# Two calls moved in a hand-written engine order: the input transposes ahead of the projection on TensorE, the probability transpose ahead of the second norm on VectorE

## The chip, the cores and the metric

The kernel runs on one core of a Trainium2 chip. The metric is the device time of one execution in microseconds; the kernel before was executed three times and the median counts. The trace used here is of one execution of the kernel before, taken by the hardware profiler. Engine names: TensorE is PE (PEld for its weight loads), VectorE is DVE, ScalarE is ACT, GpSimd is POOL, and SP is the engine that issues most of the DMAs.

## The reference, cut to what matters

The input x is 8 x 256 x 256 x 64, all in float32. Layer 0 is a shifted-window transformer block with 4 x 4 windows and 4 heads of 16 channels. Layer 1 is a Fourier layer along the first spatial axis.

```python
q, k, v = split(xw @ qkv_w.T + qkv_b)                  # xw: x, rolled and cut into windows of 16 tokens
attn = normalize(q) @ normalize(k).T * scale + bias    # 16 x 16 per window and head
a = softmax(attn) @ v @ proj_w.T + proj_b
x = x + layernorm(a, norm1_g, norm1_b)
h = gelu(x @ fc1_w.T + fc1_b) @ fc2_w.T + fc2_b
x = x + layernorm(h, norm2_g, norm2_b)
trend = moving_average(x, 25)                          # layer 1
ys = einsum("bmnc,cmk->bknc", rfft(x - trend)[:, :128], w_real + 1j * w_imag)
out = trend + irfft(pad(ys))
```

## The kernel before, in words

There are three stages. The first mixes the Fourier matrices with the weights and writes them to `mix`. The second is layer 0; it writes `y` and takes most of the time. The third multiplies `y`, channel by channel, with the mixed matrices. The change touches the second stage alone.

Layer 0 cuts its input into 512 groups. One group is four rows of the image, 1024 tokens, laid out as 128 partitions x 512 columns. The groups go through a software pipeline that is eleven steps deep: in step s each engine works on group s (`i0`), s-1 (`i1`), up to s-11, each at another point of the computation. Each engine has its own `step` function, a fixed list of calls, which is its program order; `over_groups` repeats it (unrolled 2 times on PE, 4 on ACT, 8 on DVE and POOL). An engine executes its list strictly in that order, and every call first waits for the semaphores of its producers and of the last readers of the buffer that it overwrites (`need`, `after`). SP has its own list (`turn`, `load_x`, `store_y`).

The order of one step, with the lines by which the profile names the calls:

- PE: `first_layer` twice (L595), `weighted` (L551), `scores` (L531), `project` (L563), `turn_x` (L492), `second_layer` twice (L607), `project_qk` (L502), `project_v` (L512), `variances` (L579, L583).
- ACT: `keep_o` (L698), first `gelu` (L730), `square1` (L704), second `gelu` (L730), `keep_x` (L674), a table load (L737), `square2` (L710), `log_norm` (L679), `root_norm` (L686), `exponent` (L692), `log_norms` (L716), `root_norms` (L724), a table load (L744).
- DVE: `regroup_x` (L855), `normed1` (L913), `add1` (L922), `normed2` (L928), `gain2` (L934), `turn_prob` (L907), `sum_squares` (L862), `bias` (L879), `maximum` (L888), `turn_k` (L868), `turn_q` (L874), `qk_out` (L840), `v_out` (L849), `sum_prob` (L894), `invert` (L901).
- POOL: `divide` (L1043), `square` (L991), `expand_v` (L1005), `clamp` (L998), `add2` (L1054), `shift` (L1037), `scale_norm` (L1013), `norm_k` (L1019), `norm_q` (L1028).
- SP: `load_x` (L341), `copy_x` (L346), `copy_x1` (L351), `swap_halves` (L364), `spread_p` (L358), `spread_k` (L371), and every second step `store_y` (L377).

The dependencies around the two moved calls:

- `turn_x(i0)` transposes the group's input into a PSUM bank that has two names, `XT` and `PV`. `weighted(i6)` has just filled this bank, and `keep_o(i6)` on ACT copies it out. So `turn_x` waits for `keep_o` of the same step. `keep_x` on ACT reads the transposed input, but stands behind the second `gelu`.
- `project(i7)` reads what `keep_o` copied out a step earlier, and overwrites a bank that `add1(i8)` reads in this step, so it waits for `add1`. `square1(i7)` on ACT waits for `project`; the second `gelu` stands behind it.
- `second_layer(i9, 0, ...)` waits for the first `gelu` and for `gain2(i10)`, which reads the bank that it overwrites. `second_layer(i9, 1, ...)` waits for the second `gelu`.
- `turn_prob(i5)` waits for `divide(i5)` on POOL and for `weighted(i6)` on PE. `spread_p` on SP sends its result on for the next step's `weighted`, and stands in the SP list behind `swap_halves`, which waits for `square1`.

Of the kernel before, what the change touches and what calls it, by code (L numbers as in the profile page):

```python
# [83 lines left out]
def swin_then_fourier(nc, x, qkv_wt, qkv_b, v_b, proj_wt, proj_b, logit_scale, cpb_w1t, cpb_b1, cpb_w2t,  # L84
# [11 lines left out]
    with ExitStack() as ctx:  # L96
# [125 lines left out]
        def there(g):  # L222

            return not isinstance(g.base, int) or 0 <= g.base + g.off < G

        def need(eng, s, g, per=1):

            if there(g):
                assert isinstance(g.base, int) or PEEL + g.off >= 0
                eng.wait_ge(s, g.base * per + (g.off + 1) * per)  # L230

        def need_norms(eng, s, g, h):

            if there(g) or there(h):
                eng.wait_ge(s, h.base + (h.off + 3))

        def after(eng, *users):

            for s, g in users:
                if there(g):  # L240
                    need(eng, s, g)
                    return

        def settled(eng):

            eng.sem_inc(passed, 1)

        def before(g, n=1):
            return Group(g.base, g.off - n)

        def need_slot(eng, s, g, n, loads=1):

            if there(g):
                r, per = ring(g, n), 16 * loads // n
                eng.wait_ge(s[r], g.base * per + (g.off - r + n) * per)

        def ring(g, n):

            return (g.off + (g.base if isinstance(g.base, int) else 0)) % n
# [11 lines left out]
        def ago(s, k):  # L271
            return [Group(s, k - d) for d in range(LAG + 2)]
# [153 lines left out]
        def _(pe):  # L426
# [57 lines left out]
            def step(s, k):  # L484
                i0, i1, i2, i3, i4, i5, i6, i7, i8, i9, i10, i11 = ago(s, k)

                def turn_x(g):
                    if there(g):
                        need_slot(pe, x_in, g, 2, 2)
                        after(pe, (oT_sb, i6), (xT_sb, before(g)))  # L490
                        for p in range(4):
                            ins = pe.transpose(XT.rearrange("p (x r j e) -> p r x e j", x=N, r=4, e=2)[:, p],  # L492
                                               xin[ring(g, 2)][:, p, :], ident)
                        ins.then_inc(xT_ps, 1)
# [22 lines left out]
                def scores(g):  # L517
                    if there(g):
                        need(pe, qT_sb, g)
                        need(pe, kTx_in, g, 16 * 4)  # L520
                        if there(i8) or there(i10):
                            need_norms(pe, l12_sb, i8, i10)
                        else:
                            need(pe, biased, before(g))
                        settled(pe)
                        sv = SB.rearrange("p (q a c m e) -> p q a c m e", q=2, a=2, c=4, e=2)
                        for a in range(2):
                            for q in range(2):
                                for e in range(2):
                                    for p in range(4):  # L530
                                        ins = mm(sv[32 * p:32 * p + 32, q, a, :, :, e], qT[:, a * 4 + p, q, e:64:2],  # L531
                                                 kTx[:, :, a * 4 + p, q, e:32:2], start=True, stop=True,
                                                 tile_position=(0, 32 * p))
                        ins.then_inc(S_ps, 1)

                def weighted(g):
                    if there(g):
                        need(pe, pTx_in, g, 16 * 4)
                        need(pe, v0_sb, g)
                        need(pe, v1_sb, g)  # L540
                        if there(i8) or there(i10):
                            need_norms(pe, l12_sb, i8, i10)
                        else:
                            need(pe, oT_sb, before(g))
                            need(pe, xT_sb, i1)
                        settled(pe)
                        ov = PV.rearrange("p (a s c n) -> p a s c n", a=2, s=4, c=4)
                        for a in range(2):
                            for c in range(4):
                                for h in range(HEADS):  # L550
                                    ins = mm(ov[32 * h:32 * h + 32, a, :, c, :], vexp[:, a * 4 + c, h, :, :],  # L551
                                             pTx[:, :, h // 2, a * 4 + c, h % 2, :], start=True, stop=True,
                                             tile_position=(0, 32 * h))
                        ins.then_inc(pv_ps, 1)

                def project(g):
                    if there(g):
                        need(pe, oT_sb, g)
                        need(pe, x1_sb, before(g))
                        d1 = D1.rearrange("p (x e) -> p x e", e=2)  # L560
                        for e in range(2):
                            for a in range(2):
                                ins = mm(d1[a * C:a * C + C, :, e], wpe[:, e, :], oT[ring(g, 2)][:, a * 256:(a + 1) * 256],  # L563
                                         start=True, stop=True, tile_position=(0, a * C))
                        ins.then_inc(proj_ps, 1)
# [33 lines left out]
                def second_layer(g, kk, done):  # L599
                    if there(g):  # L600
                        if kk == 0:
                            need(pe, gelu0, g)
                            need(pe, yg_sb, before(g))
                        else:
                            need(pe, gelu1, g)
                        for a in range(2):
                            ins = mm(H2[a * C:a * C + C, :], w2[:, kk, :], hT[kk][:, a, :],  # L607
                                     start=(kk == 0), stop=(kk == 1), tile_position=(0, a * C))
                        ins.then_inc(done, 1)
# [2 lines left out]
                first_layer(i9, 1, MB, fc1b_ps)  # L612
                weighted(i6)
                scores(i4)
                project(i7)
                turn_x(i0)
                second_layer(i9, 0, fc2a_ps)
                second_layer(i9, 1, fc2b_ps)
                project_qk(i1)
# [1 line left out]
                variances(i7, i9)  # L621

            over_groups(pe, step, 2)


# [147 lines left out]
        def _(dve):  # L773
# [59 lines left out]
            def step(s, k):  # L833
                i0, i1, i2, i3, i4, i5, i6, i7, i8, i9, i10, i11 = ago(s, k)
# [68 lines left out]
                def turn_prob(g):  # L903
                    if there(g):
                        need(dve, probs, g)
                        need(dve, pv_ps, before(g))
                        dve.transpose(pT, prob[ring(g, 2)]).then_inc(pT_sb, 1)  # L907

                def normed1(g):
                    if there(g):  # L910
                        need_norms(dve, r12_sb, i8, i10)
                        need(dve, x1_sb, before(g))
                        stt(D1, D1, be1, r12[:, 0, :], ALU.add, ALU.mult).then_inc(dn1_sb, 1)  # L913

                def add1(g):
                    if there(g):
                        need(dve, dn1_sb, g)
                        need(dve, xr_in, g, 16)
                        need(dve, y_sb, before(g, 4))
                        need(dve, fc1b_ps, before(g, 2))  # L920
                        need_slot(dve, x1r_in, before(g, 2), 4)
                        stt(x1T[ring(g, 2)], D1, g1, xr8[ring(g, 8)], ALU.mult, ALU.add).then_inc(x1_sb, 1)  # L922

                def normed2(g):
                    if there(g):
                        need_norms(dve, r12_sb, i8, i10)
                        need(dve, yg_sb, before(g))
                        stt(H2, H2, be2, r12[:, 1, :], ALU.add, ALU.mult).then_inc(dn2_sb, 1)  # L928

                def gain2(g):  # L930
                    if there(g):
                        need(dve, dn2_sb, g)
                        need(dve, y_sb, before(g))
                        ts(yg, H2, g2, o12, ALU.mult, ALU.add).then_inc(yg_sb, 1)  # L934

                regroup_x(i1)
                normed1(i8)
                add1(i8)
                normed2(i10)
                gain2(i10)  # L940
                turn_prob(i5)
                sum_squares(i2)
                bias(i4)
                maximum(i4)
# [5 lines left out]
                invert(i4)  # L950

            over_groups(dve, step, 8)


# [151 lines left out]
```

## Time and profile before

| what | value |
|---|---|
| median of 3 runs | 7448.26 us (7441.91 to 7449.24) |
| the profiled execution's own time | 7448.26 us |
| its span in the trace | 7446.5 us |
| PE busy over the span | 6695.2 us, 90% |
| DVE busy | 5882.9 us, 79% |
| ACT busy | 5632.4 us, 76% |
| POOL busy | 5203.3 us, 70% |

Busy shares are over all three stages; they do not say how near an engine is to being the limit within layer 0. For that, windows from the middle of layer 0 are used. PE's busy time counts pipelined matmuls whose ends are modelled, and is no measure of how full it is.

### The profile page before, as it was taken

Reading aid. Unit: us, or ns where it says so; the run is one execution under the profiler, and the core shown is the slowest. Engines: PE = TensorE matmul, PEld = TensorE weight load, DVE = VectorE, ACT = ScalarE, POOL = GpSimd, SP = SyncE. Lnnn points to the kernel's source line nnn. Section 1 sums busy time; section 2 is a strip of 40 time slices with the busy share of each in tenths; the row PEclk is TensorE's granted clock in tenths of the full one; section 3 lists DMA queues with packets and bytes.
Section 4 is the critical chain, followed back from the end, with each engine's and each line's share of the span. In section 5 each row is a group of like instructions: output and inputs, shape, how many; then the busy total and the mean of one; then the engine's idle time right before and its main releaser. Section 6 shows DMA issues by size and latency. Waiting matters only on the chain.

```text
span 7446.5 us, 278601 instructions
## 1 busy us (share of the span) xinstructions
PE 6695.2 (90%) x105272; PEld 4108.3 (55%) x105272; DVE 5882.9 (79%) x8031; ACT 5632.4 (76%) x7004; POOL 5203.3 (70%) x5128
## 2 busy tenths in 40 slices
PE   8899999999999999999999999999999998877886
PEld 5555555555555555555555555555555555766775
DVE  1599999999999999999999999999999994212221
ACT  1488888888888888888888888888888886212221
POOL 0488888888888888888888888888888883000000
PEclk9999999999999999999999999999999999988898
DMA  2355666666666666666656666666666656999999
GB/s 97 115 154 158 159 158 159 158 159 158 158 160 160 160 159 159 158 159 159 160 158 159 159 159 159 158 159 159 160 160 160 159 158 187 335 356 344 330 335 340
DMA packets 1486082, 1370.67 MB, mean 184 GB/s; under 512 B 670097, under 2 KB 1080081, under 8 KB 1481875
## 3 DMA queue, kind: packets, MB, share of 16 engines
q1 hardware_dynamic: 1481412, 1235.63, 60.1%
q10 hardware_dynamic: 4608, 134.22, 4.2%
q8 instruction: 38, 0.62, 0.0%
q14 instruction: 24, 0.20, 0.0%
HBM read 412.97 MB, written 285.21 MB: 94 GB/s over the span
## 4 chain that ended last, share of the span: by engine, by line
PE 52%; DVE 17%; ACT 12%; issue 11%; DMA 5%; SPq 1%; DVEq 1%; ACTq 0%; POOL 0%; POOLq 0%
PE ps L632 11%; PE ps L595 7%; ACT mats L730 5%; PE ps L502 5%; PE ps L563 4%; PE ps L607 4%; PE ps L579 4%; DMA out<-arena 4%; PE ps L531 4%; ACT arena L716 4%; PE ps L551 4%; ACT arena L724 4%; PE ps L512 3%; DVE arena L840 3%; DVE arena L862 3%
## 5 line engine op out<-in xcount | busy, mean ns | idle before, releaser
L607 PE MATMUL ps<-mats,arena 128*64 128x512 f32 x4096 | 1105.4, 618 | 145.7 <-ACT mats L730 139.5
L991 POOL TENSOR_TENSOR arena<-arena 128x1024 f32<-128x1024 f32 x512 | 981.0, 1916 | 270.1 <-DVE arena L840 270.1
L730 ACT ACTIVATE mats<-ps,arena 128x1024 f32<-128x1024 f32 x1024 | 1132.8, 1106 | 0.0
L632 PE MATMUL ps<-rows,mats 128*128 128x256 f32 x4096 | 914.9, 387 | 239.0 <-ACT arena L751 172.1
L595 PE MATMUL ps<-arena 64*128 64x512 f32 x4096 | 1018.8, 615 | 97.8 <-DVE arena L840 87.8
L1005 POOL TENSOR_TENSOR arena<-arena 128x512 f32<-128x512 f32 x1024 | 1042.6, 1038 | 3.2 <-PE ps L551 3.2
L632 PEld LDWEIGHTS ps<-rows,mats 128*128 128x128 f32 x4096 | 795.4, 195 | 359.0 <-ACT arena L751 176.3
L957 DVE COPY arena<-ps 128x512 f32 x256 | 269.3, 1068 | 882.7 <-PE ps L632 563.6
L751 ACT ACTIVATE arena<-ps 128x512 f32 x256 | 272.4, 1086 | 875.7 <-PE ps L632 544.6
L1054 POOL TENSOR_TENSOR ystripe<-arena 128x512 f32<-128x512 f32 x512 | 781.1, 1526 | 40.2 <-DVE arena L934 40.2
L595 PEld LDWEIGHTS ps<-arena 64*128 64x128 f32 x4096 | 364.4, 185 | 770.6 <-issue 361.6
L502 PEld LDWEIGHTS ps<-arena 64*128 64x128 f32 x8192 | 499.7, 188 | 411.7 <-ACT arena L674 319.7
L551 PEld LDWEIGHTS ps<-rows,arena 128*32 128x32 f32 x32768 | 481.6, 110 | 388.8 <-issue 388.7
L1043 POOL TENSOR_TENSOR arena<-arena 128x512 f32<-128x512 f32 x512 | 590.1, 1152 | 147.3 <-DVE arena L901 146.1
L716 ACT ACTIVATE arena<-ps,arena 128x1024 f32<-128x1024 f32 (+1 forms) x514 | 571.5, 1112 | 156.8 <-PE ps L583 153.7
L737 ACT ACT_TABLE_LOAD x522 | 669.7, 1283 | 9.3
L744 ACT ACT_TABLE_LOAD x522 | 669.7, 1283 | 9.2
L531 PE MATMUL ps<-rows,arena 128*32 128x64 f32 x32768 | 617.7, 226 | 27.4 <-issue 15.1
L563 PE MATMUL ps<-arena 128*64 128x256 f32 x4096 | 557.8, 391 | 77.8 <-DVE arena L922 53.8
L579 PE MATMUL ps<-arena 64*64 64x512 f32 x2048 | 550.7, 612 | 79.9 <-issue 67.1
L874 DVE STREAM_TRANSPOSE arena<-arena 128x1024 f32<-128x1024 f32 x512 | 615.9, 1203 | 0.0
L840 DVE TENSOR_TENSOR arena<-ps,arena 128x1024 f32<-128x1024 f32 x512 | 607.5, 1187 | 8.0 <-PE ps L502 8.0
(94 smaller groups left out, 14211.4 us busy)
## 6 DMA issues: line engine op xcount, KB each, us to landing
arena<-arena SPq DMA_DIRECT2D x1024, 256.0 KB, 2.7
rows<-arena SPq DMA_DIRECT2D x4096, 64.0 KB, 2.0
arena<-in_x SPq DMA_DIRECT2D x1024, 128.0 KB, 3.2
arena<-arena SPq DMA_DIRECT2D x1024, 128.0 KB, 2.4
y<-ystripe SPq DMA_DIRECT2D x512, 256.0 KB, 3.3
mats<-mix SPq DMA_DIRECT2D x512, 256.0 KB, 3.4
rows<-y SPq DMA_DIRECT2D x512, 256.0 KB, 4.1
out<-arena ACTq DMA_DIRECT2D x32, 4096.0 KB, 27.9
```

Source lines behind the costliest of these rows:

```text
L502: ins = mm(MA[:, a, p * P:(p + 1) * P], xT[ring(g, 2)][a * C:a * C + C, p * P:(p + 1) * P], wqkv[a * C:a * C + C, 0:2 * C], start=True, st ...
L531: ins = mm(sv[32 * p:32 * p + 32, q, a, :, :, e], qT[:, a * 4 + p, q, e:64:2], kTx[:, :, a * 4 + p, q, e:32:2], start=True, stop=True, til ...
L563: ins = mm(d1[a * C:a * C + C, :, e], wpe[:, e, :], oT[ring(g, 2)][:, a * 256:(a + 1) * 256], start=True, stop=True, tile_position=(0, a * C))
L579: ins = mm(V1[b * C:b * C + C, :], ones[a * C:a * C + C, a * C:a * C + C], sq1x[a * C:a * C + C, :], start=True, stop=True, tile_position= ...
L595: ins = mm(M[:, a, :], w1[a * C:a * C + C, kk * P:(kk + 1) * P], x1T[ring(g, 2)][a * C:a * C + C, :], start=True, stop=True, tile_position ...
L607: ins = mm(H2[a * C:a * C + C, :], w2[:, kk, :], hT[kk][:, a, :], start=(kk == 0), stop=(kk == 1), tile_position=(0, a * C))
L632: ins = mm(ps[:, j, k * T:(k + 1) * T], amat[j][:, r * T + k * P:r * T + (k + 1) * P], xch[j][:, r * T:(r + 1) * T], start=(r == 0), stop= ...
L716: f(l12[:, k, :], VV[:, k, :], ACT.Ln, bias=eps).then_inc(l12_sb, 1)
L730: f(hT[kk], M, ACT.Gelu, bias=b1[:, kk:kk + 1]).then_inc(done, 1)
L840: tt(qk[ring(g, 2)].rearrange("p w s n -> p s w n"), MA.rearrange("p a (s w n) -> p (a s) w n", s=4, w=2), bqkv[:, 0:2 * C].rearrange("p ( ...
L991: tt(sq, q, q, ALU.mult).then_inc(squared, 1)
L1005: tt(vexp.rearrange("p s h e d -> p (s h) e d")[:, :, e, :], vb[ring(g, 4)].rearrange("p (n d) -> p n d", d=HD), par[:, e:e + 1].unsqueeze ...
```

## The change

On PE, `turn_x(i0)` is called ahead of `project(i7)` and no longer behind it. On DVE, `turn_prob(i5)` is called right behind `add1(i8)`, ahead of `normed2(i10)` and `gain2(i10)`. Nothing is added or removed, and every wait on a semaphore stays with its call.

```diff
@@ PE step
                 weighted(i6)
                 scores(i4)
+                turn_x(i0)
                 project(i7)
-                turn_x(i0)
                 second_layer(i9, 0, fc2a_ps)
@@ DVE step
                 normed1(i8)
                 add1(i8)
+                turn_prob(i5)
                 normed2(i10)
                 gain2(i10)
-                turn_prob(i5)
                 sum_squares(i2)
```

## Rows read from the trace of the kernel before

**Rows 1.** Busy time by window, the middle of layer 0, 2000 to 5000 us.

```profile
2000.00:5000.00 3000.00, 2802.91 (x50946) 1595.23 (x50944) 2820.23 (x3896) 2684.23 (x3378) 2636.49 (x2597) 1.00 0.60 159
```

**Rows 2.** Who waited for whom in that window: total us, times, longest us.

```profile
ACT arena L704 <- PE ps L563: 108.9, 230, 1.3
PE ps L607 <- ACT mats L730: 70.9, 260, 0.3
ACT arena L674 <- DMA arena<-arena: 52.1, 97, 1.0
PE ps L563 <- DVE arena L922: 26.7, 33, 0.8
```

**Rows 3.** PE's timeline, two steps: start us, us, instructions, [idle before <- releaser].

```profile
3189.60 1.10 PE L551 MATMUL ps<-rows,arena 128*32 128x64 f32 x64
...
3191.70 1.08 PE L563 MATMUL ps<-arena 128*64 128x256 f32 x8
3192.71 0.66 PE L492 MATMUL ps<-arena 128*128 128x128 f32 x4
3193.30 1.08 PE L607 MATMUL ps<-mats,arena 128*64 128x512 f32 x4
3194.64 1.08 PE L607 MATMUL ps<-mats,arena 128*64 128x512 f32 x4 [0.27 <-ACT mats L730]
3195.65 1.16 PE L502 MATMUL ps<-arena 64*128 64x128 f32 x16
...
3199.01 1.99 PE L595 MATMUL ps<-arena 64*128 64x512 f32 x8 [0.34 <-DVE arena L840]
3200.93 1.10 PE L551 MATMUL ps<-rows,arena 128*32 128x64 f32 x64
...
3203.92 1.08 PE L563 MATMUL ps<-arena 128*64 128x256 f32 x8 [0.81 <-DVE arena L922]
...
3206.88 1.08 PE L607 MATMUL ps<-mats,arena 128*64 128x512 f32 x4 [0.28 <-ACT mats L730]
...
3213.24 1.10 PE L551 MATMUL ps<-rows,arena 128*32 128x64 f32 x64
```

**Rows 4.** ACT's timeline, from two steps earlier to the end of the first of them.

```profile
3170.24 0.69 ACT L704 ACTIVATE arena<-ps,arena 128x512 f32<-128x512 f32 x1 [0.27 <-PE ps L563]
...
3183.73 0.60 ACT L674 ACTIVATE arena<-ps 128x512 f32<-128x512 f32 x1 [0.43 <-DMA arena<-arena]
...
3191.28 0.60 ACT L698 ACTIVATE arena<-ps 128x512 f32<-128x512 f32 x1
...
3192.90 0.69 ACT L704 ACTIVATE arena<-ps,arena 128x512 f32<-128x512 f32 x1
3193.49 1.11 ACT L730 ACTIVATE mats<-ps,arena 128x1024 f32<-128x1024 f32 x1
...
3202.26 0.60 ACT L698 ACTIVATE arena<-ps 128x512 f32<-128x512 f32 x1
```

**Rows 5.** DVE's timeline, the same two steps.

```profile
3192.25 0.81 DVE L934 TENSOR_SCALAR arena<-ps,arena 128x512 f32<-128x512 f32 x1
3192.98 0.70 DVE L907 STREAM_TRANSPOSE arena<-arena 128x512 f32<-128x512 f32 x1
...
3200.72 1.24 DVE L855 COPY arena<-arena 128x512 f32<-128x512 f32 x1 [0.19 <-issue]
...
3203.03 0.75 DVE L922 SCALAR_TENSOR_TENSOR arena<-ps,arena 128x512 f32<-128x512 f32 x1 [0.40 <-DVE ps L913]
...
3204.48 0.81 DVE L934 TENSOR_SCALAR arena<-ps,arena 128x512 f32<-128x512 f32 x1
```

**Rows 6.** POOL's timeline at the start of the second of them.

```profile
3200.61 1.06 POOL L1043 TENSOR_TENSOR arena<-arena 128x512 f32<-128x512 f32 x1 [0.49 <-DVE arena L901]
```

**Rows 7.** SP's timeline: a DMA issue of two steps earlier.

```profile
3172.12 2.51 SPq L358 DMA_DIRECT2D rows<-arena  x4
```

**Rows 8.** All instructions of the line L855 in the span, duration ns min/median/max.

```profile
L855 DVE COPY arena<-arena x512: 360/370/1765, 271.3 to 6157.5; 128x512 f32<-128x512 f32 x171
```

## The prediction

> **What bounds the kernel now.** I read the busy times by window first, since the change lies in layer 0 alone. In its middle TensorE is granted its full clock (1.00, the 2.4 GHz level), and DVE, ACT and POOL are busy 2820, 2684 and 2636 of 3000 us [rows 1]. No engine is full and none is idle, so the pipeline is held by a loop that runs through several engines. The reader should look for that loop, not for a busiest engine.
>
> The list of waits comes second. The wait of PE for the second gelu occurs 260 times in this window, once in each step [rows 2]. So one step takes 3000 / 260 = 11.54 us on average, and 512 groups pass through each call. ACT waits for `project` in 230 of the 260 steps, 108.9 us in all or 0.42 us a step. But PE's `project` waits for `add1` in only 33 steps [rows 2]. In the other 227 steps `project` starts as soon as PE reaches it, so whatever is put ahead of it delays it.
>
> The timelines come third. The step that starts at 3189.60 is an ordinary one of 11.33 us; the next one takes 12.31 us (3200.93 to 3213.24) [rows 3]. In that one DVE's `regroup_x` takes 1.24 us [rows 5], where its median is 0.37 [rows 8]; it starts at 3200.72 while POOL's `divide` runs from 3200.61 to 3201.67 [rows 6], and ends 0.29 after it. I found this long step once in every eight, where DVE's and POOL's loop bodies begin anew.
>
> **The move of `turn_x`.** It removes nothing: four transposes, no DMA. Their place on PE is 0.59 us wide, from 3192.71 to the next call at 3193.30 [rows 3]. Before, it stood behind `project`, and its time was covered by ACT, which was busy with `square1` and the second gelu until 3194.60; PE's second half of `second_layer` started only at 3194.64 [rows 3, 4]. That cover is large: 0.27 us of waiting was still left. So where it stands now it costs nothing.
>
> Ahead of `project` it has no such cover in an ordinary step. It also brings a new neighbour. `turn_x` waits for `keep_o`, and the waiting instruction has `project` queued behind it. `keep_o` ran from 3191.28 to 3191.88, and PE would reach `turn_x` at 3191.70 [rows 3, 4]. So it starts at about 3191.92, and `project` at 3192.51 and not 3191.70. Behind `project` wait `square1`, the second gelu, `keep_x` and all else on ACT, then `second_layer`, `project_qk` and `variances` on PE, then the norms on ACT, then `keep_o` again. That closes a loop within one step, from `keep_o` to the next `keep_o`, which did not exist before, because `project` reads the `keep_o` of the step before. Its length:
>
> - `keep_o` itself: 0.60 [rows 4];
> - from its end to `turn_x`: 0.04, the lag from the gelu's end at 3194.60 to PE's start at 3194.64 [rows 3, 4];
> - `turn_x`: 0.59 [rows 3];
> - from the start of `project` to the next `keep_o`: 3202.26 - 3191.70 = 10.56 [rows 3, 4].
>
> The sum is 11.79 us. The start of `project` to that of `square1` (3192.90 - 3191.70 = 1.20) is within the 10.56, and so are the two table loads. Some 0.2 us waits remain in it, between variances that PE has just finished and ACT's logarithm; they follow from PE's own order and do not shrink.
>
> The other loops lie lower. PE alone: 11.33, less the 0.34 in which `first_layer` waited for DVE, plus 0.59, is 11.58 [rows 3]. The loop through SP: in half of the steps `keep_x` waits for a DMA, `copy_x`, that SP issues late (97 waits, 52.1 us [rows 2]). From the end of `square1` at 3170.93 to `keep_x` at 3183.73 are 12.80 us, from there to `keep_o` at 3191.28 are 7.55, then 0.60 + 0.04 + 0.59, and 1.89 from the start of `project` to the end of `square1` [rows 3, 4]: 23.47 for two steps, or 11.74 for one. That is only 0.05 below 11.79, so a late landing can still lengthen a step. I allow 0 to 0.05 a step, 0 to 26 us, and take 10. DVE has slack at 11.79: its busy time is 2820 / 260 = 10.85 a step [rows 1, 2].
>
> 11.79 against 11.54 is 0.25 us a step, times 512 is 128 us. The whole 0.59 is not lost, since the waits of ACT for DMA and of `first_layer` for DVE (above) and most of the extra time of the long step are taken up by it.
>
> **The move of `turn_prob`.** It takes 0.70 us [rows 5], and `normed2` and `gain2` come later by that; from `sum_squares` on DVE is where it was. `gain2` releases the first half of `second_layer`. In the ordinary step it ended at 3193.06; it would end at 3193.76, and PE would start at about 3193.90 with the 0.14 that `add1` took to release `project` (3203.78 to 3203.92 [rows 3, 5]). PE needs 1.01 for it, as for the second half (3194.64 to 3195.65 [rows 3]), so it is done by 3194.91. With `project` where it is now that is 0.27 late; with `project` 0.81 later, the second gelu ends at about 3195.41, and the move is hidden under it. In the long step `gain2` would end at 3205.29 + 0.70 = 3205.99, PE would start at 3206.13 and be done at 3207.14, against 3206.88 now: 0.26, in 64 steps, 17 us. If `turn_x` were free, the cover would be gone and the price up to 0.27 x 512 = 138 us; below nothing it cannot go by an earlier transpose, since `spread_p` is not released by it: SP issued it at 3172.12, behind `swap_halves`, which cannot start before `square1` ends at 3170.93 [rows 4, 7], and `square1` comes later now. POOL's `add2`, the other reader of `gain2`, stands behind `clamp`, which needs `sum_squares`: hidden.
>
> The Trainium skill (SBUF — State Buffer, Who interferes with whom) says that a copy in a two-port mode and a POOL instruction lock each other out for a whole instruction; by it the new order could cost or save whole stalls of DVE. The trace agrees for `regroup_x` (360 to 1765 ns [rows 8]). The case in which the new order removes this collision is the fourth rival.
>
> **The sum.** 128 + 17 + 10 = 155 us on the profiled execution, whose own time is 7448.26, which is also the median of the runs: 7603 us, 2.1% slower.
>
> **The rivals.**
> - *Partly hidden.* PE takes less than 0.59 for `turn_x` there, or only the steps without the DMA wait are lengthened, while the other half keeps 11.54: 128 / 2 = 64 us, about 7512. For it: 97 of 260 steps have slack of that kind [rows 2]. Against: the loop is closed in every step. The Trainium skill (TensorE: Matmul & The Clock Gate, Architectural detail: the array is 16× 32×32, not 1× 128×128) says that TensorE pulls weight loads ahead of matmuls in flight; by that rule a part of the weight load of `project` would vanish under `turn_x`, and the time would lie between this rival's and the forecast. The 0.59 already holds the same overlap with its successor [rows 3], so I take nothing off for it.
> - *Additive.* Nothing takes it up: 0.59 x 512 = 302 us, 7750, and with the 17 us of the other move 7767. It needs that every present wait survives. Against: the loop of 11.79 has none of them.
> - *No change.* `turn_x` fills the wait for `add1` in front of `project`. In the long step that is so (0.81 [rows 3]). But it is 33 of 260 steps [rows 2]. About 7448.
> - *Faster.* The collision of `regroup_x` with `divide` disappears, because POOL and DVE drift apart, and the move itself is hidden. Then the long step is as long as the others: (12.31 - 11.33) x 64 = 63 us, 7386. It decides if `regroup_x` starts before `divide`, 0.11 us earlier than now [rows 5, 6]. Against: both follow the same DVE call, and the new loop is longer in any case.
>
> **How the numbers follow.** Forecast 0.68, partly hidden 0.13, additive 0.07, no change 0.06, faster 0.06. A change within 0.2%, 15 us, cannot be told from none. The low end reaches to the partly hidden case, a little above its 7512; the high end takes the forecast with 0.05 for the DMA (7619) and half the way to the additive one: 7515 to 7690. Slower 0.87, same 0.07, faster 0.06: all of the forecast, partly hidden and additive cases but 0.01 are slower.
>
> **What the profile after would show.** `project` starts about 0.6 us after `turn_x` in every step, and PE waits for `keep_o` (L698) before `turn_x` in most steps. ACT's wait before `square1` grows from 0.42 to about 0.83 us a step, its wait for the DMA before `keep_x` mostly vanishes. DVE waits longer for `root_norms` ahead of `normed1`. The window 2000 to 5000 holds some 253 steps and not 260. The long step shrinks to within 0.3 us of the others. `gain2` holds up `second_layer` only once in eight steps. The prediction is wrong if `project` still starts on `add1` in most steps, if PE does not wait for `keep_o`, or if SP or POOL ends last.

## The result, and the profile after

The changed kernel takes 7624.29 us (median of 4 runs, 7623.63 to 7629.12) against 7448.75 for the kernel before. The ratio is 1.0234, with a 95% interval from 1.0223 to 1.0247: 2.3% slower, or 175.5 us. The forecast was 7603 us. The span of the profiled execution is 7617.0 us, against 7446.5 before.

PE's timeline of the kernel after, one ordinary step and the start of the next (start us, us, instructions, [idle before <- releaser]); compare [rows 3]:

```profile
3204.55 1.10 PE L551 MATMUL ps<-rows,arena 128*32 128x64 f32 x64
3205.53 1.18 PE L531 MATMUL ps<-rows,arena 128*32 128x64 f32 x64
3206.98 0.63 PE L492 MATMUL ps<-arena 128*128 128x128 f32 x4 [0.26 <-ACT arena L698]
3207.53 1.08 PE L563 MATMUL ps<-arena 128*64 128x256 f32 x8
3209.01 1.08 PE L607 MATMUL ps<-mats,arena 128*64 128x512 f32 x4 [0.39 <-DVE arena L934]
3210.49 1.08 PE L607 MATMUL ps<-mats,arena 128*64 128x512 f32 x4 [0.40 <-ACT mats L730]
...
3216.37 1.10 PE L551 MATMUL ps<-rows,arena 128*32 128x64 f32 x64
```

ACT's timeline of the same step of the kernel after; compare [rows 4]:

```profile
3206.23 0.60 ACT L698 ACTIVATE arena<-ps 128x512 f32<-128x512 f32 x1
...
3208.74 0.69 ACT L704 ACTIVATE arena<-ps,arena 128x512 f32<-128x512 f32 x1 [0.91 <-PE ps L563]
3209.33 1.11 ACT L730 ACTIVATE mats<-ps,arena 128x1024 f32<-128x1024 f32 x1
...
3214.59 1.11 ACT L716 ACTIVATE arena<-ps,arena 128x1024 f32<-128x1024 f32 x1 [0.48 <-PE ps L583]
...
3218.10 0.60 ACT L698 ACTIVATE arena<-ps 128x512 f32<-128x512 f32 x1
```

From one `keep_o` (L698) to the next are 3218.10 - 3206.23 = 11.87 us. The loop can be read off part by part. `keep_o` takes 0.60 and ends at 3206.83. `turn_x` (L492) starts 0.15 later, at 3206.98. `project` (L563) starts 0.55 after that, at 3207.53. From there to the next `keep_o` are 10.57. The sum is 11.87, as it must be, since these parts cover the step from end to end. That they are one loop is shown by the waits at the hand-overs: `turn_x` waits for `keep_o` (0.26), `square1` (L704) for `project` (0.91), the second half of `second_layer` (L607) for the second gelu (0.40), and `log_norms` (L716) for the variances (0.48). The part of 10.57 us is as long as it was in the ordinary step before (10.56), where this loop did not exist. In the window from 2000 to 5000 us no step from one `keep_o` to the next is shorter than 11.87 us, 219 of 251 take 11.87 or 11.88, and the longest takes 12.18.

The list of waits of the kernel after, 2000 to 5000 us (total us, times, longest us); compare [rows 2]:

```profile
ACT arena L704 <- PE ps L563: 229.5, 252, 0.9
DVE ps L913 <- ACT arena L724: 155.9, 252, 0.8
PE ps L607 <- ACT mats L730: 114.7, 252, 0.7
PE ps L607 <- DVE arena L934: 81.2, 220, 0.5
PE ps L492 <- ACT arena L698: 71.0, 252, 0.3
ACT arena L674 <- DMA arena<-arena: 5.6, 22, 0.4
```

There are 252 steps in this window and not 260, so 3000 / 252 = 11.90 us a step on average. PE waits for `keep_o` ahead of `turn_x` in every step. It no longer waits for `add1` ahead of `project`; that line, 33 times before, is gone. ACT waits for `project` in every step, 0.91 us in the mean. Its wait for `copy_x` ahead of `keep_x` has shrunk from 52.1 to 5.6 us, so the loop through SP holds few steps now. DVE waits for `root_norms` (L724) in every step, 155.9 us in all.

### The profile page after: what moved, and what is told of

Read it like the earlier page. It is cut to its first block, busy times and chain, and to the rows that moved or that the text cites. A ratio compares the mean times of both kernels' runs of the same rounds, so it can differ in the third digit from the quotient of the medians.

```text
span 7617.0 us, 278601 instructions
## 1 busy us (share of the span) xinstructions
PE 6695.2 (88%) x105272; PEld 4078.5 (54%) x105272; DVE 5889.3 (77%) x8031; ACT 5593.4 (73%) x7004; POOL 5235.2 (69%) x5128
## 4 chain that ended last, share of the span: by engine, by line
PE 52%; ACT 24%; issue 16%; DMA 4%; ACTq 2%; SPq 1%; POOL 0%; DVE 0%; POOLq 0%; DVEq 0%
PE ps L632 11%; ACT mats L730 7%; ACT arena L716 7%; PE ps L502 7%; PE ps L607 7%; PE ps L563 7%; PE ps L579 7%; PE ps L512 6%; ACT L744 5%; PE ps L492 4%; ACT arena L698 4%; DMA out<-arena 4%; PE ps L466 1%; ACTq L230 1%; PE ps L457 1%
## 5 line engine op out<-in xcount | busy, mean ns | idle before, releaser
L607 PE MATMUL ps<-mats,arena 128*64 128x512 f32 x4096 | 1104.7, 616 | 410.8 <-ACT mats L730 234.2
L1005 POOL TENSOR_TENSOR arena<-arena 128x512 f32<-128x512 f32 x1024 | 1042.6, 1038 | 3.4 <-PE ps L551 3.3
L607 PEld LDWEIGHTS ps<-mats,arena 128*64 128x64 f32 x4096 | 211.3, 135 | 1085.1 <-ACT mats L730 696.0
L716 ACT ACTIVATE arena<-ps,arena 128x1024 f32<-128x1024 f32 (+1 forms) x514 | 571.2, 1111 | 263.3 <-PE ps L583 260.0
L502 PEld LDWEIGHTS ps<-arena 64*128 64x128 f32 x8192 | 500.0, 188 | 411.8 <-ACT arena L674 407.4
L704 ACT ACTIVATE arena<-ps,arena 128x512 f32<-128x512 f32 x512 | 351.9, 687 | 479.0 <-PE ps L563 479.0
L551 PEld LDWEIGHTS ps<-rows,arena 128*32 128x32 f32 x32768 | 481.7, 110 | 391.0 <-issue 391.0
L913 DVE SCALAR_TENSOR_TENSOR ps<-ps,arena 128x512 f32<-128x512 f32 x512 | 388.5, 759 | 336.6 <-ACT arena L724 336.6
L1043 POOL TENSOR_TENSOR arena<-arena 128x512 f32<-128x512 f32 x512 | 631.6, 1234 | 10.6 <-DVE arena L901 9.8
L862 DVE TENSOR_REDUCE arena<-arena 128x64 f32<-128x1024 f32 x512 | 618.8, 1209 | 9.5 <-POOL arena L991 9.5
```

Of the source, the lines that this page charges most:

```text
L502: ins = mm(MA[:, a, p * P:(p + 1) * P], xT[ring(g, 2)][a * C:a * C + C, p * P:(p + 1) * P], wqkv[a * C:a * C + C, 0:2 * C], start=True, st ...
L716: f(l12[:, k, :], VV[:, k, :], ACT.Ln, bias=eps).then_inc(l12_sb, 1)
L1005: tt(vexp.rearrange("p s h e d -> p (s h) e d")[:, :, e, :], vb[ring(g, 4)].rearrange("p (n d) -> p n d", d=HD), par[:, e:e + 1].unsqueeze ...
L1043: tt(pr, pr, rs.rearrange("p (n e) -> p n e", e=2).unsqueeze(2).to_broadcast([P, N, N, 2]), ALU.mult).then_inc(probs, 1)
```

## The experiments

Each experiment was timed beside the kernel before on the same chip. The first four below were on a chip on which the kernel before took 7472.29 us. The transposes twice in the new place and the last experiment had one with 7447.90, and the other four one with 7444.42. So the ratios are what can be compared between them.

**Only turn_x moved.**

```diff
 scores(i4)
+turn_x(i0)
 project(i7)
-turn_x(i0)
```

> Only turn_x is moved ahead of project; DVE keeps its order. Theory A, the loop keep_o -> turn_x -> project -> square1 -> ... -> keep_o sets the step: its length does not contain the VectorE move, so the step stays at the 11.87 us of the changed kernel and the time at 7624 us, give or take 12. Theory B, the two moves each cost a share (TensorE's own order grows by one slot of transposes, and the later gain2, for which the first half of second_layer waits in 220 of 252 steps of the changed kernel, costs the rest): this kernel gives back the VectorE share of 80 to 138 us and takes 7490 to 7545 us.

Measured: ratio 1.0226 (1.0209 to 1.0243). That is the whole cost of both moves within the intervals. Two rows of its list of waits:

```profile
PE ps L492 <- ACT arena L698: 71.9, 252, 0.3
ACT arena L674 <- DMA arena<-arena: 17.2, 57, 0.8
```

The count is again 252 steps, with `turn_prob` in its old place. Theory B gave 1.006 to 1.013 and falls. The second row, `keep_x`'s wait for `copy_x`, is the one to compare with for the two kernels below that were timed on the same chip.

**Only turn_prob moved.**

```diff
 add1(i8)
+turn_prob(i5)
 normed2(i10)
 gain2(i10)
-turn_prob(i5)
```

> Only turn_prob is moved ahead of normed2 and gain2; TensorE keeps its order. Theory A: the cover is gone, because project is not delayed, so the 0.70 us later gain2 makes the second half of second_layer up to 0.27 us late in an ordinary step and 0.26 in the long one: between 17 and 138 us slower, I take 7530 us. If the two moves were additive, this and the kernel with turn_x alone would add up to the 175 us of both. A third reading, that the VectorE move is hidden by itself, gives 7448 us.

Measured: ratio 1.0002 (0.9992 to 1.0011, 10 runs). The third reading holds: this move costs nothing even without the cover of the other. I had taken 7530 us and was wrong. PE's timeline and DVE's of an ordinary step show why:

```profile
3198.76 1.08 PE L563 MATMUL ps<-arena 128*64 128x256 f32 x8
3199.78 0.66 PE L492 MATMUL ps<-arena 128*128 128x128 f32 x4
3200.69 2.11 PE L607 MATMUL ps<-mats,arena 128*64 128x512 f32 x8 [0.26 <-DVE arena L934]
3202.73 1.16 PE L502 MATMUL ps<-arena 64*128 64x128 f32 x16
```

```profile
3197.77 0.75 DVE L922 SCALAR_TENSOR_TENSOR arena<-ps,arena 128x512 f32<-128x512 f32 x1 [0.29 <-DVE ps L913]
3198.44 0.70 DVE L907 STREAM_TRANSPOSE arena<-arena 128x512 f32<-128x512 f32 x1
...
3199.82 0.81 DVE L934 TENSOR_SCALAR arena<-ps,arena 128x512 f32<-128x512 f32 x1
```

PE does wait for `gain2` (L934), 0.26 us. But both halves of `second_layer` then run as one block of eight, without the pause for the second gelu. `project_qk` (L502) starts 3.97 us after `project`, where it was 3195.65 - 3191.70 = 3.95 before [rows 3]. The move took the time out of a wait that stood behind it. Several small terms made my 0.27 us too large. `gain2` ended 2.11 us after `add1` here and 1.51 before (3203.78 to 3205.29 [rows 5]), so the transpose costs 0.60 and not the 0.70 of its record, since records of neighbours on DVE overlap. PE started 0.06 after `gain2` ended (3200.63 to 3200.69), not 0.14; over the window it is 0.05 or 0.15, 0.10 in the mean. `project` followed `add1` by 0.24 in this step and not by 0.15, but that is this step alone: 0.15 is the commonest value in both kernels. In such steps it is the first half of `second_layer` that is shorter than I took it: the second half starts 0.88 to 0.94 after it, not 1.01. In the window `project_qk` starts 3.95 to 3.98 us after `project` in every step, with the move and without it.

**The two waits of turn_x swapped.**

```diff
+after(pe, (oT_sb, i6), (xT_sb, before(g)))
 need_slot(pe, x_in, g, 2, 2)
-after(pe, (oT_sb, i6), (xT_sb, before(g)))
```

> The changed kernel, with the two waits of turn_x (for keep_o and for the loaded input) called in the other order. In the trace of the changed kernel the wait for keep_o is an instruction of its own and the wait for the input is attached to the weight load behind it; 0.144 us pass from keep_o's end to the first transpose, where a wait attached to a weight load passed in 0.05. Theory A: the lag lies in the loop once per step, so it falls to about 0.05, the step to 11.78 us and the time to 7576 us. Rival: the lag belongs to keep_o's completion, or the step is not set by this loop; then 7624 us.

Measured: ratio 1.0203 (1.0186 to 1.0220), against 1.0226 of the kernel with `turn_x` alone on this chip; the intervals overlap. The expected 1.017 was not reached and lies outside the interval. Its list of waits:

```profile
ACT arena L704 <- PE ps L563: 223.3, 252, 0.9
PE ps L492 <- ACT arena L698: 58.9, 249, 0.3
ACT arena L674 <- DMA arena<-arena: 14.9, 51, 0.5
```

The wait for `keep_o` did get shorter (58.9 and not 71.0 us), but there are still 252 steps. In the trace the lag from the end of `keep_o` to `turn_x` alternates between 0.05 and 0.13 us, where it was 0.14 in the mean, and `turn_x`'s slot is 0.59, where it was 0.56 (0.55 by the rounded rows above). `keep_x`'s wait for `copy_x` is 14.9 us, against 5.6 in the result's run. But it is 17.2 in the kernel with `turn_x` alone on this chip, so the swap did not bring it. Whether this wait takes a part of the gain back is what the run with `copy_x` first (below) was for.

**keep_o ahead of the table load.**

```diff
 keep_o(i6)
+act.preload_act_table_set(GELU_SET)
 gelu(i9, 0, MA, fc1a_ps, fc2a_ps, gelu0)
...
 root_norms(i7, i9)
-act.preload_act_table_set(GELU_SET)
```

> The changed kernel, with ScalarE's table load for the gelus issued behind keep_o and no longer ahead of it. Theory A: the 1.28 us of the load leave the part between root_norms and keep_o, turn_x no longer waits for keep_o, and another loop sets the step: weighted, keep_o, table load, first gelu, square1, second gelu, then TensorE back to weighted, some 11.74 us, so about 7550 us (7520 to 7590). Theory B, in which TensorE's own order is what costs: the load is only moved within ScalarE's list and first gelu comes 0.6 us later, so 7624 us or more.

Measured: ratio 1.0181 (1.0164 to 1.0198), so 0.5% below the 1.0226 of `turn_x` alone on the same chip, where 1% was expected. A part of its timeline, ACT and PE:

```profile
3202.16 1.10 PE L551 MATMUL ps<-rows,arena 128*32 128x64 f32 x64
...
3203.33 0.60 ACT L698 ACTIVATE arena<-ps 128x512 f32<-128x512 f32 x1 [0.74 <-PE ps L551]
3203.95 1.28 ACT L733 ACT_TABLE_LOAD   x1
3204.29 0.66 PE L492 MATMUL ps<-arena 128*128 128x128 f32 x4
3204.88 1.08 PE L563 MATMUL ps<-arena 128*64 128x256 f32 x8
3205.25 1.11 ACT L730 ACTIVATE mats<-ps,arena 128x1024 f32<-128x1024 f32 x1
3206.26 0.68 ACT L704 ACTIVATE arena<-ps,arena 128x512 f32<-128x512 f32 x1
```

`keep_o` now waits for `weighted` (L551), and PE does not wait for `keep_o`: the loop of the changed kernel is cut. The next one has taken over, as foretold: `weighted` on PE, then `keep_o`, the table load, the first gelu and `square1`, these four on ACT without a gap. Its steps take 11.71 to 11.80 us in most cases, where some 11.74 was expected. The list of waits shows this, and `keep_x` waiting for `copy_x`:

```profile
ACT arena L698 <- PE ps L551: 197.2, 253, 1.0
ACT arena L674 <- DMA arena<-arena: 26.2, 78, 0.6
```

That second wait is 26.2 us, against 17.2 with `turn_x` alone on this chip. The expectation left it out; that it makes up the whole difference to the expected 1% is not shown. Cutting a loop pays down to the next one and not its own length.

**The transposes twice, in the old place.** The second set writes the same values.

```diff
-for p in range(4):
+for p in 2 * list(range(4)):
     ins = pe.transpose(...)
```

> The kernel before, with the four transposes of turn_x issued twice, one set behind the other, in their old place behind project (the second set writes the same values). Theory A: there they stand under ScalarE's square1 and second gelu. In the ordinary step second_layer would start at 3193.30 + 0.56 = 3193.86 and needs some 0.9 us for its first half (1.94 us for both, of which the second half is ready to follow, in the kernel with turn_prob moved alone), so its second half would be 0.1 us late at most: a ratio to before of 1.000 to 1.007. Theory B, in which a slot of transposes costs 0.56 us a step wherever it stands: 287 us, a ratio of 1.038.

Measured: ratio 1.0000 (0.9991 to 1.0010, 10 runs). A whole slot of transposes more in every step, behind `project`, costs nothing. PE's timeline shows the cover used up:

```profile
3206.38 1.08 PE L563 MATMUL ps<-arena 128*64 128x256 f32 x8 [0.83 <-DVE arena L922]
3207.39 1.09 PE L492 MATMUL ps<-arena 128*128 128x128 f32 x8
3208.42 2.00 PE L607 MATMUL ps<-mats,arena 128*64 128x512 f32 x8
3210.35 1.16 PE L502 MATMUL ps<-arena 64*128 64x128 f32 x16
```

Both halves of `second_layer` follow without a pause, and `project_qk` starts 3.97 us after `project`, against 3.95 before [rows 3].

**The transposes twice, in the new place.** The same edit in the changed kernel.

> The changed kernel, with the four transposes of turn_x issued twice ahead of project (the second set writes the same values). Theory A: ahead of project a slot of transposes lies in the loop with nothing over it, so the second slot of 0.56 us comes on top of 11.87 in every step, 287 us, ratio 1.062 to before; in the old place behind project the same doubling cost nothing. Rival: the cost of the move is the new wait for keep_o and not the slot; the second set would then hide where the first did, ratio 1.023.

Measured: ratio 1.0523 (1.0505 to 1.0540), 0.029 above the changed kernel's 1.0234, or some 215 us. PE's timeline, and ACT's of two steps:

```profile
3005.61 1.06 PE L492 MATMUL ps<-arena 128*128 128x128 f32 x8 [0.29 <-ACT arena L698]
3006.61 1.08 PE L563 MATMUL ps<-arena 128*64 128x256 f32 x8
```

```profile
3004.87 0.60 ACT L698 ACTIVATE arena<-ps 128x512 f32<-128x512 f32 x1
...
3017.19 0.60 ACT L698 ACTIVATE arena<-ps 128x512 f32<-128x512 f32 x1
```

The step is 12.32 us. The slot is 1.00 us for eight transposes and 0.55 for four, so the second set adds 0.45, times 512 is 230 us. Theory A holds for the place; the size it gave (0.56) was too large, and why a second set takes less than the first is not shown. Together with the run before, this is the answer to where the cost comes from. It is the same four instructions, with the same wait, and their price is 0 in one place and 0.45 us a step in the other.

**copy_x ahead of load_x on SP, in the kernel before.** Written so in all three loops of SP:

```diff
+copy_x(Group(d * 8, k - 2))
 load_x(d * 2 + k // GPS, k % GPS, Group(d * 8, k))
 turn(d * 8, k - 1)     # no longer calls copy_x
```

> The kernel before, with copy_x put ahead of load_x in SP's list and nothing else changed. In the trace of before, keep_x stands still for copy_x's landing in half of the steps, 0.24 us a step in the mean. Theory A (this wait is one of the loops that set the step of before, beside the one through add1 and qk_out at 11.33 us): the step falls from 11.55 to about 11.45 us, the time by 50 us, ratio 0.993 (0.988 to 0.998). Rival: the wait is slack, and the loop through VectorE sets the step anyway; ratio 1.000.

Measured: ratio 0.9923 (0.9907 to 0.9940). The step of the kernel before was held by that landing too; `keep_x`'s wait (L676 here) fell from 52.1 us to 6.2:

```profile
ACT arena L676 <- DMA arena<-arena: 6.2, 15, 0.5
```

**The same, with the swapped waits, in the changed kernel.**

> The changed kernel with the two waits of turn_x swapped, and copy_x ahead of load_x in SP's list. In the run with the waits swapped alone the loop was 0.07 us shorter in every second step, and keep_x's wait for copy_x took that back in the others. Theory A: with that wait gone the loop through keep_o alone sets the step: 0.60 + 0.09 + 0.584 + 10.57 = 11.84 us at the lags seen there, or 11.80 if the short lag of 0.054 us holds in all steps; 11.80 to 11.84 against 11.548 of before is a ratio of 1.017 to 1.020, at least 0.001 below the swapped waits alone. Rival: keep_x's wait was not what took it back; then 1.0203 again.

Measured: ratio 1.0210 (1.0193 to 1.0227). Theory A gave 1.020 at the lags that were seen and 1.017 at the short one in every step, and at least 0.001 less than the swapped waits alone. It was not less than their 1.0203, though `keep_x`'s wait for `copy_x` is gone from the list of waits. So the times speak for the rival: that wait had not taken back a gain that they could show. PE's timeline of two steps (L494 is `turn_x`, L700 `keep_o`):

```profile
3199.85 0.66 PE L494 MATMUL ps<-arena 128*128 128x128 f32 x4 [0.18 <-ACT arena L700]
3200.44 1.08 PE L565 MATMUL ps<-arena 128*64 128x256 f32 x8
...
3211.74 0.65 PE L494 MATMUL ps<-arena 128*128 128x128 f32 x4 [0.29 <-ACT arena L700]
```

The short lag holds in every second step only (PE's loop body holds two steps, and one of the two copies kept the long one). In the long one 3211.74 - 3199.85 = 11.89 us pass. In the trace the steps alternate between 11.81 and 11.88 or 11.89, 11.85 in the mean. A mean lag shorter by 0.05 us, with a slot longer by 0.03, is worth some 0.02 us a step, 10 us or 0.14%. The times cannot tell that from no change, so the worth of the swap stays open.

**copy_x first, and add1's wait for normed1 last, in the kernel before.**

```diff
-need(dve, dn1_sb, g)
 need(dve, xr_in, g, 16)
 ...
 need_slot(dve, x1r_in, before(g, 2), 4)
+need(dve, dn1_sb, g)
```

> As the kernel before with copy_x first, and in add1 the wait for normed1 (dn1_sb) is called last and no longer first of five. In the trace of before, the waits that follow it run one by one after normed1 has ended, and add1 starts 0.27 us behind it in the mean. add1 lies in the loop that sets the step. Theory A: the gap falls to some 0.05 us, and the step by 0.1 to 0.2 us more: ratio 0.975 to 0.989 to before. Rival: the order in which a call lists its waits does not change the gap, or add1 is not in the loop: the same ratio as with copy_x first alone.

Measured: 7346.72 us, ratio 0.9871 (0.9854 to 0.9887). This is the fastest kernel of the study, 1.3% below the kernel before and 3.5% below the changed one. The two DVE rows of one step (L915 is `normed1`, L924 `add1`):

```profile
3208.64 0.76 DVE L915 SCALAR_TENSOR_TENSOR ps<-ps,arena 128x512 f32<-128x512 f32 x1 [0.23 <-ACT arena L726]
3209.53 0.75 DVE L924 SCALAR_TENSOR_TENSOR arena<-ps,arena 128x512 f32<-128x512 f32 x1
```

`add1` starts 0.13 us after `normed1` ends, where it was 0.40 in the long step of [rows 5]. Over the window the gap is 0.12 in the mean and was 0.28 in the kernel before. Against the 0.9923 with `copy_x` first alone, `add1`'s waits are worth 0.5%, and the intervals do not meet. So the order in which this call lists its waits had a price: the one that comes last in time was listed ahead of four others.

**Both edits in the changed kernel.** The diffs are those of the two kernels above.

> The changed kernel with the two edits that took 1.3% off the kernel before (copy_x ahead of load_x in SP's list; in add1 the wait for normed1 called last). Theory A: neither copy_x nor add1 is in the loop through keep_o, turn_x and project, so the step stays at 11.87 us and the ratio at 1.022 to 1.0235. Rival: the loops of before, a little longer, still set the step after the change; then these edits take 1.3% off here too, ratio 1.010.

Measured: ratio 1.0225 (1.0208 to 1.0242). The edits that took 1.3% off the kernel before take nothing off this one. PE's timeline:

```profile
3201.62 0.63 PE L494 MATMUL ps<-arena 128*128 128x128 f32 x4 [0.29 <-ACT arena L700]
3202.18 1.08 PE L565 MATMUL ps<-arena 128*64 128x256 f32 x8
3213.50 0.63 PE L494 MATMUL ps<-arena 128*128 128x128 f32 x4 [0.29 <-ACT arena L700]
```

3213.50 - 3201.62 = 11.88 us. Neither `copy_x` nor `add1` is in the loop that sets the changed kernel's step.

## Why the prediction was right, and where its terms were off

- *The loop that takes over.* Right. The wait of PE for `keep_o` is there in every step, and each hand-over of the loop shows a wait. That the loops through `copy_x` and `add1` do not matter any more is shown by the last run (1.0225 with both shortened), and that the loop needs `keep_o` where it stands by the run with `keep_o` ahead of the table load (1.0181, and PE waits for it no more). That the slot costs only in the new place is shown by the two doublings (1.0000 and 1.0523, against 1.0234).
- *The length of the loop, 11.79 us.* Too short by 0.08. The term that was mis-sized is the lag from `keep_o`'s end to `turn_x`: 0.04 was taken from the second gelu's release of `second_layer`, and it is 0.15 (3206.83 to 3206.98). The runs with the waits swapped, in which it is 0.05 in every second step, show that it hangs on how the two waits of `turn_x` are laid out. `turn_x`'s slot is 0.55 and not 0.59, and the rest is 10.57 and not 10.56. With these, 11.87 - 11.54 = 0.33 a step, times 512 is 169 us.
- *33 steps in which `project` waits for `add1`.* The count was read too literally: the list of waits leaves out the short ones. By the starts in the trace before, PE could begin `project` some 1.12 us after `scores` began; in 129 of the 260 steps it began later than 1.20, and then 0.15 after `add1`'s end. So `add1` held `project` in half of the steps and not in one of eight. The sum of the forecast did not use the count, but the case against *No change* did: a part of the slot was covered in many more steps than that, and *No change* fails because the new loop is longer. The corrected count fits with the gain that shortening `add1`'s gap brought in the kernel before. The list also puts 51 of the waits down to `keep_o`, which `project` does not wait for in the same step:

```profile
PE ps L563 <- ACT arena L698: 10.1, 51, 0.2
```

- *17 us for turn_prob in the long step.* Wrong: it costs nothing measurable, 1.0002 by itself, and 1.0226 for the other move alone leaves nothing for it. The step that failed is that PE's first half of `second_layer`, started 0.14 after `gain2`, would end 0.26 late. In the kernel after, PE still waits for the second gelu behind that half in all 252 steps, so it is never late. The sign that went with it failed too: `gain2` was to hold up `second_layer` once in eight steps, and does so in 220 of 252, under the cover of that gelu.
- *The bound of up to 138 us for it without its cover.* This was much too high, for the same reason.
- *10 us for late landings.* Near what is left of the wait. 5.6 us of waiting in 3000 remained in the profile after, some 11 us over layer 0.
- *The rivals.* All four fall. For partly hidden the steps with slack would have kept 11.54, but none is shorter than 11.87; for additive the old waits would have survived. No change and faster are ruled out by the time. The sentence on weight loads that I cited from the Trainium skill (TensorE: Matmul & The Clock Gate, Architectural detail) is not borne out as a saving here. The slot of `turn_x` is 0.55 here, but 0.59 in the same place ahead of `project` where `keep_o` is early (3204.29 to 3204.88), so the 0.04 do not come from the new neighbour. In the kernel after, the first weight load of `project` starts together with its first matmul, at 3207.53, only 0.08 before the record of the transposes ends (3206.98 + 0.63):

```profile
3207.53 0.63 PEld L563 LDWEIGHTS ps<-arena 128*64 128x64 f32 x8 [0.17 <-issue]
```

- *The long step.* Right: it is gone; no step is more than 0.31 above the others. `regroup_x` itself did not get faster (median 0.57 us against 0.37 before, the longest 1.36 against 1.77), but DVE now waits for `root_norms` behind it in every step, which takes this up.

The two wrong sizes had opposite signs: the loop's 128 us should have been 169, and the 17 us nothing. That the total came closer (155 forecast, 175.5 measured) than its terms is luck.

## What to carry to other kernels

In a software pipeline in which no engine is full, look for the loop that sets the step: follow one call from its start to its start in the next step, and add up. In this kernel a slot of transposes cost nothing where another engine's work covered it, behind `project`, and a second set cost its full 0.45 us once it lay in the loop. The move also brought a wait with it, for `keep_o`, that closed a loop which had not been there. Two cautions on reading: the parts of a step always add up to the step, so look for a wait at each hand-over; and the list of waits leaves out short ones, so a small count in it does not clear a producer. Shortening one loop pays only down to the next, and pays nothing in a kernel that another loop holds (0.9871 in the kernel before, and 1.0225 against 1.0234 in the changed one).

## What the runs showed of the hardware

- For `turn_x` the lag from `keep_o`'s end to its start was 0.14 us in the mean while the wait for `keep_o` was an instruction of its own ahead of a weight load that carried the input's wait. With the two calls swapped it was 0.05 in one step and 0.13 in the next, alternating with the copy of the loop body.
- Five waits ahead of one DVE instruction, the one that is last in time listed first, cost 0.40 us between two dependent instructions in the long step; with that one listed last 0.13 were left. Over the window the mean went from 0.28 to 0.12.
- Ahead of `project`, four 128x128 float32 transposes take 0.55 us of PE's order and eight take 1.00.
